# A decoder block on one core: the products with values of cross-attention taken two at a time

## The diff under test

The four products with values of an item are issued in two pairs, the first pair in step 3 and the second in step 7, in place of one each in steps 1, 3, 5 and 7. All else of the list stays. The fourth product is still the last of step 7 for TensorE, and ScalarE's copy of the result still follows in the same step.

```diff
--- before.py
+++ after.py
@@ -222,8 +222,8 @@
         ops += units[1:]
         if k in turns and (m_left >= turns[k][2] if turns[k][0] != "o" else kv >= 2):
             ops.append(("t",) + turns[k])
-        if kv >= 1 and m_left >= -1 and k % 2:
-            ops.append(("pv", k // 2))
+        if kv >= 1 and m_left >= -1 and k % 4 == 3:
+            ops += [("pv", k // 2 - 1), ("pv", k // 2)]
         ops.append(("end", k))
     return ops
```

## What the kernel has to compute

```python
x = x + attn(layernorm(x), w_qkv, w_proj)              # causal, 16 heads, 4 groups
x = x + xattn(layernorm(x), ctx_512, ctx_512)          # the change acts here
x = x + ffn(layernorm(x), gate_w, w1, w2, w3, sw1, sw2, sw3)   # 8 experts, top 2, and a shared one

def xattn(q, k, v):       # q [4, 512, 512], k = v [4, 512, 128]
    qh = q.reshape(B, S, KV, G, D)      # KV = 8, G = 4, D = 16
    kh = vh = k.reshape(B, S, KV, D)
    weights = softmax(einsum('bskgd,btkd->bkgst', qh, kh) / sqrt(D))
    return einsum('bkgst,btkd->bskgd', weights, vh).reshape(B, S, E)
```

## Baseline

| What | Value |
|---|---|
| time, median of 3 | 1869.42 us |
| profiled execution, its own time | 1871.37 us |
| span of its profile | 1869.6 us |
| TensorE matmul busy | 1805.9 us (97%) |
| VectorE busy | 1061.9 us (57%) |
| ScalarE busy | 981.3 us (52%) |
| products with values of cross-attention | from 929.5 to 1355 us of the span |
| granted TensorE clock, mean | 0.989 |

### Its profile

The page is one execution under the profiler, slowest core; times in us unless marked ns, Lnnn a source line. Parts: engine busy times, 40 slices in busy tenths (PEclk is TensorE's granted clock), DMA queues, the critical chain, the costliest instruction groups (busy, mean ns, idle before and its releaser), DMA issues.

```text
span 1869.6 us, 26543 instructions
## 1 busy us (share of the span) xinstructions
PE 1805.9 (97%) x9769; PEld 1289.8 (69%) x9769; DVE 1061.9 (57%) x2125; ACT 981.3 (52%) x2045; POOL 290.2 (16%) x831
## 2 busy tenths in 40 slices
PE   5999999999999999999899999999999999999998
PEld 4677677777777777765544444444389999999997
DVE  7433434343433434355587888879654247667666
ACT  3533444444443434433488888888742136666651
POOL 1000000000000000014145353453111500000015
PEclk9999999999999999999999999999989999999999
DMA  4100000000000000000000007000010448778746
GB/s 146 35 1 1 23 1 34 1 1 23 34 1 1 23 1 1 1 7 6 1 1 7 1 2 272 1 1 1 1 49 34 158 146 293 270 272 306 267 163 226
DMA packets 73375, 131.49 MB, mean 70 GB/s; under 512 B 4512, under 2 KB 35232, under 8 KB 73248
## 3 DMA queue, kind: packets, MB, share of 16 engines
q1 hardware_dynamic: 68128, 113.01, 17.3%
q0 software_dynamic: 5120, 16.78, 2.6%
HBM read 96.75 MB, written 33.03 MB: 69 GB/s over the span
## 4 chain that ended last, share of the span: by engine, by line
PE 85%; DVE 7%; ACT 6%; issue 1%; DMA 0%; POOL 0%; ACTq 0%
PE ps L152 38%; PE ps L158 11%; PE ps L1055 8%; PE ps L1273 8%; PE ps L977 6%; PE ps L1156 6%; PE ps L1136 4%; DVE xmax L1573 3%; PE ps L1146 2%; ACT xp L1400 2%; ACT o_t L1407 1%; PE ps L1209 1%; ACT k L1350 1%; DVE nmax L1546 1%; DVE stats L169 1%
## 5 line engine op out<-in xcount | busy, mean ns | idle before, releaser
L1573 DVE TENSOR_REDUCE xmax<-ps 128x1 f32<-128x512 f32 x512 | 324.8, 684 | 73.3 <-PE ps L1136 69.9
L1400 ACT ACTIVATE xp<-ps 128x512 f32<-128x512 f32 x512 | 281.1, 612 | 55.8 <-PE ps L1146 55.7
L1332 ACT ACTIVATE probs<-ps,nmax 128x128 f32<-128x128 f32 (+3 forms) x256 | 135.4, 529 | 291.1 <-DVE nmax L1546 290.1
L1546 DVE TENSOR_REDUCE nmax<-ps 128x1 f32<-128x128 f32 (+3 forms) x256 | 125.0, 488 | 231.2 <-PE ps L977 229.9
L977 PE MATMUL ps<-k_t,q_t 128*128 128x128 f32 (+3 forms) x512 | 195.9, 465 | 0.0
L1136 PE MATMUL ps<-k,q 64*128 64x512 f32 x496 | 190.9, 452 | 3.4 <-DVE xmax L1573 3.2
L1146 PE MATMUL ps<-q3m,k 64*128 64x512 f32 x512 | 191.6, 452 | 2.1 <-ACT xp L1400 2.0
L1136 PEld LDWEIGHTS ps<-k,q 64*128 64x128 f32 x496 | 78.7, 184 | 130.5 <-DVE xmax L1573 47.3
L1055 PE MATMUL ps<-pt,v_s 128*128 128x128 f32 (+3 forms) x512 | 156.6, 450 | 2.8 <-ACT pt L1370 2.0
L158 PE MATMUL ps<-ident,probs 128*128 128x128 f32 x704 | 125.4, 283 | 23.8 <-DVE probs L1511 15.3
L158 PEld LDWEIGHTS ps<-ident,probs 128*128 128x128 f32 x704 | 90.2, 145 | 75.2 <-issue 40.6
(11 more groups left out here) (179 smaller groups left out, 3355.4 us busy)
## 6 DMA issues: line engine op xcount, KB each, us to landing
w_raw<-in_w_t SPq DMA_DIRECT2D x56, 704.0 KB, 6.1
w_raw<-in_w_t SPq DMA_DIRECT2D x28, 768.0 KB, 5.8
rows_x<-w_raw SPq DMA_DIRECT2D x1, 9984.0 KB, 30.3
mixed<-rows_x SPq DMA_DIRECT2D x39, 256.0 KB, 4.3
rows_y<-y_s SPq DMA_DIRECT2D x39, 256.0 KB, 5.4
w_raw<-in_w_qkv_t SPq DMA_DIRECT2D x4, 1536.0 KB, 6.6
res<-in_x SPq DMA_DIRECT2D x4, 1024.0 KB, 12.0
w_raw<-in_w_proj_t SPq DMA_DIRECT2D x4, 1024.0 KB, 5.4
```

The lines of the kernel that those rows point to most:

```text
L1332: act.activation(probs[:, u % 4, 0:w], ps[:, S_BANK + u % 2, 0:w], ACT.Exp, bias=nmax[:, u % 4:u % 4 + 1], accum_out=rsum[:, u % 4:u % 4 + ...
L1400: act.activation(xp[:, kv % 2, h, t, :], ps[:, XST + BANKS[n], :], ACT.Exp, scale=X_SCALE).then_inc(s_xe, 1)
L1546: dve.tensor_reduce(nmax[:, u % 4:u % 4 + 1], ps[:, S_BANK + u % 2, 0:w], AX_X, ALU.max, negate=True).then_inc(s_max, 1)
L1573: dve.tensor_reduce(xmax[:, slot, i, h:h + 1], ps[:, bank, :], AX_X, ALU.max, negate=True).then_inc(s_xmax, 1)
```

## A guess before measuring

The prediction took cross-attention to be bound by engines waiting for each other in a woven chain, not TensorE alone. Its terms summed to +1.15 us an item, at most +36 us, likelier +32: 1901 us, range 1886 to 1911.

## Measured

The kernel now needs 2.1% more time.

| Kernel | Median us | Range us | Ratio to before, 95% interval |
|---|---|---|---|
| before | 1869.63 | 1866.85 to 1872.34 | |
| changed | 1910.87 | 1902.27 to 1911.79 | 1.0213 [1.0197, 1.0229] |

The change makes the kernel 41.2 us slower. The profiled execution of the changed kernel took 1904.7 us, with a span of 1903.0 us, so the trace shows 33.4 us of the loss (1903.0 - 1869.6). The rest goes with TensorE's granted clock: this execution had 0.987, most timed ones less, as told further down.

What follows compares the result with a forecast made beforehand.

Steps and rivals of the forecast that it cites:

- The place of the loss: Cross-attention stage only, where TensorE looks full and a steady item takes 13.64 us.
- its mechanism: Steps 5 and 1: products there fill time in which TensorE would otherwise wait for VectorE's bank or ScalarE's copies.
- TensorE waits ahead of that score, and two products follow in place of one: Steps 5 to 7: last score still starts at 1007.03, TensorE waits 1 us more; +1.0 us, less 0.1.
- Two products in a row save 0.1 us: At each pair: two products cost about 0.9 us each, gaining 0.1 us a pair, 0.2 us an item.
- The first product, moved from step 1 to step 3: Steps 1 to 3: new waits return part of the 1 us moved behind them, less 0.1: about +0.25 us.
- the two waits of 0.2 us foreseen there: Step 2's turn waits for the copy of q, step 3 for ScalarE's exponentials: about 0.2 us each.
- In sum +1.15 us an item: Cross-attention: +1.15 us an item, times 31 = +36 us at most, about +32 us likelier.
- Two readings behind this: Cross-attention: 31 of 32 items run like the steady one; those where VectorE lags from the norm's work lose less.
- The rival: Cross-attention: TensorE is the only bound, its queue hides the shift, 0.2 us an item remains, 1863 us; chance of faster 0.05.

## Review

### Why the prediction was right in its way and low in its size

The prediction was 1901 us in a range of 1886 to 1911 us, slower with a chance of 0.89. Measured were 1910.87 us, 41.2 us more than before, at the very edge of that range. The place of the loss was foreseen and its mechanism too. That the number still fell inside is luck in part: the fall of TensorE's clock, about 13 us, was no term of the sum, and one term that was too large made up for some of it.

The main cause: cross-attention runs item by item (one batch and one key head, 32 in all), each in eight steps, 0 to 7, that all engines follow in order. In the second half of an item (steps 4 to 7) the last block of scores that TensorE forms in step 7 goes into a PSUM bank that VectorE frees only with the fourth of six row maxima. The third product with values, in step 5, used to fill TensorE's time until then. The score starts 4.89 us after step 4 begins in the kernel before and in the changed one alike. Moved behind it, the product prolongs the half item from 6.90 to 7.76 us. With this one product moved alone, the kernel took 1902.51 us, 32.0 us of the 41.2. With VectorE's maxima taken over half the keys in both kernels, so that the banks come free early, moving the products costs 9.7 us in place of 41.2.

Step by step:

- TensorE waits ahead of that score, and two products follow in place of one, +0.9 us net: right, 0.86 us measured. It came from noting which bank the score takes, who frees it, and that VectorE's start hangs on step 4's turn (four transposes of the output), which stays where it is.
- Two products in a row save 0.1 us: 0.14 us measured, 1.86 us for two against 1.00 for one.
- The first product, moved from step 1 to step 3, costs +0.25 us: too large, 0.07 us. Of the two waits of 0.2 us foreseen there, the one for ScalarE's copy of the queries came (0.22 us: the turn of step 2 starts 3.71 us after step 0, where it started 4.49 us after it with the 1.00 us of the product between). The one for the exponentials in step 3 did not, and the pair gave back 0.14. With that product moved alone, the item took 13.72 us instead of 13.64 and the kernel 1879.39 us.
- In sum +1.15 us an item, at most 36 us, likelier 32: the steady item lost 0.94 us (13.64 to 14.58), which is 29 us over 31. Two readings behind this were off. Not 31 of the items ran like the steady one before: of the 31 distances between turns 19 were 13.63 or 13.64 us, eight were 14.09 or 14.35 and four were shorter. And the items in which VectorE also does the norm's work hardly lost less: those of 14.09 us lost 1.0, those of 14.35 us 0.8 or more.
- What the sum didn't have is TensorE's granted clock. Most executions of the changed kernel show 0.982 to 0.987 where the kernel before shows 0.989, and the time follows it: 1898.1 us of span at 0.990, 1910.9 us at 0.982. At 0.982 the clock withholds 34 us of 1910 (0.018 x 1910), before 21 us (0.011 x 1870), 13 us more. 29 + 13 = 42 us against the 41.2 measured. This is an estimate, as what the throttle withholds need not all come to the end of the kernel. The falls can be seen in the profiled executions: one item at a clock of 0.81 took 18.15 us where four like it took 15.16 to 15.66, and with the third product moved alone three took 16.85 us at 0.90 instead of 15.20.
- The rival, that TensorE alone is the bound and that its queue hides the move, is refuted: it gave 1863 us. Its evidence was TensorE busy 97%. That figure proves no bound: the changed kernel still counts 96%, though TensorE's weight loads wait 0.45 and 0.49 us for banks in a single half item.

That two products in a row are not what costs was shown by putting both pairs in steps 1 and 5: 1872.63 us, ratio 1.0009 [0.9999, 1.0019].

What stays open is what sets off the clock's falls. One of them, in the profiled execution, follows a wait of TensorE of 0.64 us for VectorE's bank, but a like wait 15 us earlier was followed by none. In the stage, over the profiled executions of the changed kernel and of the one with the third product moved alone, four of ten such waits were. No run changed the clock alone.

### What to carry to other kernels

In a woven loop, an operation that needs nothing from the others is filler: ask for each place which wait it covers, and move it only behind a point that isn't held by another engine. To find such a point, take the operation that starts at a fixed distance from an event on another engine (here the score that uses the bank of VectorE's fourth maximum) and count what must run ahead of it and what behind. Work taken from ahead of it leaves a wait of the same length, and work put behind it is added in full: here 0.86 us, a product of 1.00 us less the 0.14 that two in a row save.

### What the runs showed of the hardware

- The order of work can go with another granted clock. Five of the kernels differ in it alone, and their mean clock runs from 0.982 to 0.993 over all executions. Four of ten waits of TensorE of 0.64 or 0.65 us were followed by a stretch at the lower level, and an item with one took 1.65 to 3 us longer; a pair of products took 3.58 us there instead of 1.86. That the waits are the cause is not shown.
- Two products in the 128x32 tiling, one behind the other between matmuls of other shapes, took 0.14 us less than two by themselves.
- A record of TensorE's matmul shows no idle time where its weight load waited 0.49 us. In a stage where TensorE seems full, the weight load's lines tell more. They say too much where a matmul still runs: before the scores that follow a product the weight load shows 0.84 us idle, which is the product's own time.
